# Weight sums and closing steps of a second layer, placed beside other stages

**Profiler page.** How to read it: one execution, slowest core, us unless ns; L and a number is a source line. 1 busy time by engine, 2 the same in 40 slices (tenths; PEclk the granted TensorE clock), 3 DMA queues, 4 the chain that set the end, 5 groups by cost and what they waited for, 6 DMA issues and landing times.

```text
span 1655.6 us, 19005 instructions; the slowest of 8 cores (1637.6 to 1655.6 us)
## 1 busy us (share of the span) xinstructions
PE 1363.6 (82%) x6466; PEld 608.7 (37%) x6466; DVE 1008.9 (61%) x902; ACT 845.9 (51%) x736; POOL 59.3 (4%) x108
## 2 busy tenths in 40 slices
PE   1689997999999999987999585133999999999727
PEld 0344443443333333333434243121444444444303
DVE  3884546349999999832364678787434545421346
ACT  4543454249999999711154678888323223223231
POOL 0000001000000000000000000000001001011000
PEclk9899999999999999998999787555999999999868
DMA  9773867436666666298337844243647668659898
GB/s 295 242 240 132 242 206 238 138 112 196 201 199 192 195 197 203 88 230 158 64 70 197 203 147 146 101 164 135 222 152 250 233 229 280 228 168 292 280 288 256
DMA packets 97022, 323.33 MB, mean 195 GB/s; under 512 B 9488, under 2 KB 17680, under 8 KB 74080
## 3 DMA queue, kind: packets, MB, share of 16 engines
q1 hardware_dynamic: 56064, 224.41, 42.3%
q0 software_dynamic: 17024, 55.65, 14.2%
q10 hardware_dynamic: 23840, 42.07, 6.8%
HBM read 283.56 MB, written 56.62 MB: 205 GB/s over the span
## 4 chain that ended last, share of the span: by engine, by line
PE 49%; DMA 18%; issue 12%; DVE 12%; ACT 7%; SPq 1%; ACTq 1%; POOL 0%; DVEq 0%; POOLq 0%
PE pm L1077 20%; PE pm L919 11%; DMA zb<-S2sc 6%; PE pm L1003 5%; PE pm L1050 4%; DVE d L744 3%; PE pm L988 3%; DMA row<-S1sc 3%; DMA WgB<-Wg 3%; DMA xt<-x_sh 2%; PE pm L966 2%; DMA w1f<-w1blk 2%; DMA ssc<-sev 1%; ACT k2T L567 1%; PE pm L1065 1%
## 5 line engine op out<-in xcount | busy, mean ns | idle before, releaser
L1077 PE MATMUL pm<-sg,k2T 128*128 128x512 bf16 x2048 | 449.8, 383 | 41.9 <-ACT sg L604 40.5
L919 PE MATMUL pm<-sl,k1T 128*128 128x512 bf16 x2048 | 467.4, 385 | 12.8 <-ACT k1T L487 12.8
L1077 PEld LDWEIGHTS pm<-sg,k2T 128*128 128x128 bf16 x2048 | 201.8, 99 | 289.7 <-issue 53.2
L919 PEld LDWEIGHTS pm<-sl,k1T 128*128 128x128 bf16 x2048 | 196.1, 99 | 281.1 <-issue 66.7
L604 ACT ACTIVATE sg<-w2f 128x2048 bf16<-128x2048 f32 x62 | 118.3, 1909 | 238.2 <-PE pm L1077 231.0
L854 DVE TENSOR_REDUCE aw<-w2f 128x1 f32<-128x2048 f32 x64 | 145.7, 2285 | 139.1 <-DMA w2f<-w2blk 139.1
L1065 PE MATMUL pm<-eyeb_t,k2c 128*128 128x128 bf16 x512 | 54.7, 285 | 125.4 <-DVE k2c L846 97.1
L430 ACT ACTIVATE sl<-w1f 128x2048 bf16<-128x2048 f32 x64 | 121.1, 1901 | 19.8 <-DMA w1f<-w1blk 12.8
L1050 PE MATMUL pm<-WoB,yfB 128*128 128x512 bf16 x512 | 119.1, 397 | 10.5 <-ACT sev L547 9.5
L1003 PE MATMUL pm<-xnT_ow,WgB 128*128 128x512 bf16 x512 | 116.4, 387 | 13.6 <-DMA WgB<-Wg 13.6
L630 DVE TENSOR_REDUCE aw<-w1f 128x1 f32<-128x2048 f32 x48 | 109.2, 2276 | 0.1
(11 more groups left out here) (109 smaller groups left out, 1302.5 us busy)
## 6 DMA issues: line engine op xcount, KB each, us to landing
w1f<-w1blk SPq DMA_DIRECT2D x80, 1024.0 KB, 7.2
w2f<-w2blk SPq DMA_DIRECT2D x64, 1024.0 KB, 5.2
S1sc<-ev ACTq DMA_DIRECT2D x128, 256.0 KB, 5.0
row<-S1sc SPq DMA_DIRECT2D x32, 1024.0 KB, 7.4
w2f<-w2blk POOLq DMA_DIRECT2D x16, 1024.0 KB, 9.7
xt<-x_sh POOLq DMA_DIRECT2D x8, 1024.0 KB, 7.4
WgB<-Wg POOLq DMA_DIRECT2D x16, 512.0 KB, 9.1
WoB<-Wo POOLq DMA_DIRECT2D x4, 2048.0 KB, 24.7
```

The source lines that it names most:

```text
L919: m = e.matmul(bank(n % 4), k1T[:, k * TOWN + t * 128:k * TOWN + (t + 1) * 128], sl_of(ib)[:, k * 512:(k + 1) * 512], start=(k == 0), stop ...
L1077: m = e.matmul(bank(t), k2T[t][:, ic * 128:(ic + 1) * 128], sg2[q % 4][:, c * 512:(c + 1) * 512], start=(ic == 0), stop=(ic == 63))
```

**Old kernel.**

| | us |
|---|---|
| median of 3 runs (1651.62 to 1671.26) | 1652.72 |
| the profiled execution, its own time | 1657.18 |
| its span on the slowest core, 7 | 1655.6 |
| spans of the 8 cores | 1637.6 to 1655.6 |
| TensorE busy (matmul) over the span | 1363.6 (82%) |
| VectorE busy | 1008.9 (61%) |
| ScalarE busy | 845.9 (51%) |
| chain that ended last: TensorE | 49% |
| chain that ended last: DMA, of which the loads of zb | 18%, 6% |

**Computes.**

```python
def activation_quant(x):
    scale = 127.0 / clip(max(abs(x), axis=-1), 1e-5)
    return clip(round(x * scale), -128, 127) / scale

def weight_quant(w):
    return sign(w) * mean(abs(w))          # one mean over the whole matrix

def bit_linear(x, w, b, dim_in):
    x_q = activation_quant(simple_rms_norm(x, dim_in))
    return einsum('bsd,od->bso', x_q, weight_quant(w)) + b

# recurrent layer: s = ((y + xn * Dp) * sigmoid(xn @ Wg + bg)) @ Wo, y from a scan
h = gelu(bit_linear(xn, w1, b1, 2048))      # w1: 8192 x 2048
f = bit_linear(h, w2, b2, 8192)             # w2: 2048 x 8192
out = x + s * silu(f)
```

**Modification.** Three things move. The sums of |w2| of blocks 48 to 63 are taken in the gate stage, one a step, from three load buffers w2e of their own. The extra loads for sums in the second layer are of blocks 32 to 47, beside passes 0 and 1, so that all sums are in before pass 2. Closing tiles 0 to 23 run beside passes 2 and 3: ScalarE does one SiLU behind each sign of blocks 36 to 59. They have three zb buffers instead of six, and two each for s and x instead of four; tiles 24 to 31 are closed in the buffers zb8.

```diff
-    for q in range(64):
-        ORDER2.append((q, True, q < 48))
-        if 16 <= q < 48 and q % 2:
-            ORDER2.append((48 + (q - 16) // 2, False, True))
+    for q in range(32):
+        ORDER2.append((q, True, True))
+        if q % 2:
+            ORDER2.append((32 + q // 2, False, True))
+    ORDER2 += [(q, True, False) for q in range(32, 64)]
...
+        w2e = [sb(f"w2e{i}", (38 + 8 * i) * KB, 2048, F32) for i in range(3)]
+
-        zb = [sb(f"zb{i}", at * KB, 512, F32) for i, at in enumerate((110, 112, 114, 116, 122, 124))]
-        sin = [sb(f"sin{i}", (126 + 2 * i) * KB, 512, F32) for i in range(4)]
-        xin = [sb(f"xin{i}", (134 + 2 * i) * KB, 512, F32) for i in range(4)]
+        zb = [sb(f"zb{i}", at * KB, 512, F32) for i, at in enumerate((110, 112, 114))]
+        sin = [sb(f"sin{i}", at * KB, 512, F32) for i, at in enumerate((116, 122))]
+        xin = [sb(f"xin{i}", at * KB, 512, F32) for i, at in enumerate((124, 4))]
...
+        def z_place(v):
+            return zb[v % 3] if v < 24 else zb8[v - 24]
...
         # SyncE, behind the loads of row for t = 0
+                if t == 0:
+                    for j in range(16):
+                        if j >= 3:
+                            e.wait_ge(abs2e, j - 2)
+                        e.dma_start(out=w2e[j % 3][:], in_=w2_hbm[48 + j]).then_inc(w2e_in[j % 3], 16)
...
         # SyncE, final_loads(v)
-                if v == 0:
-                    for i in range(8):
-                        e.wait_ge(S2_out[i], 16 * 3)
                 if db < 3:
-                    if v >= 6:
-                        e.wait_ge(o_out[v % 6], 16 * (v // 6))
-                    e.dma_start(out=zb[v % 6][:], in_=S2_hbm[v]).then_inc(z_in[v % 6], 16)
-                    if v >= 4:
-                        e.wait_ge(ms_done, v - 3)
+                    e.wait_ge(S2_out[v % 8], 16 * (db + 1))
+                    if v >= 3:
+                        e.wait_ge(o_out[v % 3], 16 * (v // 3))
+                    e.dma_start(out=zb[v % 3][:], in_=S2_hbm[v]).then_inc(z_in[v % 3], 16)
+                    if v >= 2:
+                        e.wait_ge(ms_done, v - 1)
...
-                if 4 <= v < 24:
-                    e.wait_ge(ax_done, v - 3)
+                if 2 <= v < 24:
+                    e.wait_ge(ax_done, v - 1)
...
-            for v in range(32):
+            for v in range(24):
                 final_loads(v)
-                if v >= 3:
-                    store_out(v - 3)
-            for v in range(29, 32):
+                if v >= 2:
+                    store_out(v - 2)
+            store_out(22)
+            store_out(23)
+            for v in range(24, 32):
+                final_loads(v)
+            for v in range(24, 32):
                 store_out(v)
...
         # ScalarE, before the first Square that writes k2T0
+                    if c == 0 and t == 0:
+                        e.wait_ge(abs2e, 16)
...
         # ScalarE, behind the sign of block q
-                    if q >= 53:
-                        for v in (2 * (q - 53), 2 * (q - 53) + 1):
-                            silu(v)
+                    if 36 <= q < 60:
+                        silu(q - 36)
...
         # VectorE, in the gate's step c
                 e.tensor_mul(yfB[:, c * TOWN:(c + 1) * TOWN], sf[:], gt[:]).then_inc(yf_done, 1)
+                e.wait_ge(w2e_in[c % 3], 16 * (c // 3 + 1))
+                e.reduce_sum(out=aw1[:, 112 + c:113 + c], in_=w2e[c % 3][:], axis=AX.X,
+                             apply_absolute_value=True).then_inc(abs2e, 1)
...
         # VectorE, second layer: sums to block 18, spill(0), the other sums, spill(1), the scale; then
             for v in range(32):
                 db, t = v // 8, v % 8
+                if v == 15:
+                    spill(2)
...
-                if v >= 1:
+                if v % 24 >= 1:
                     times_s(v - 1)
-                if v >= 2:
+                if v % 24 >= 2:
                     plus_x(v - 2)
...
         # GpSimd
             spill(0)
-            spill(1)
-
-            for q in range(48, 51):
+            for q in range(32, 35):
                 w2_load(PLACE2[q])
             e.wait_ge(al2_v, 1)
...
+            spill(1)
+            for q in range(35, 51):
+                w2_load(PLACE2[q])
             spill(2)
             for q in range(51, 64):
                 w2_load(PLACE2[q])
```

More of the change, by code:

```diff
@@ L126, in build_program @@
     PLACE2 = {q: i for i, (q, sign, _) in enumerate(ORDER2) if sign}
-    LAST_SUM = max(i for i in range(len(ORDER2)) if ORDER2[i][2])
     def sums_upto(q):
@@ L256, in build_program @@
         b2_in = [S(f"b2_in{i}") for i in range(2)]
-        z_in = [S(f"z_in{i}") for i in range(6)]
-        s_in = [S(f"s_in{i}") for i in range(4)]
-        xf_in = [S(f"xf_in{i}") for i in range(4)]
+        z_in = [S(f"z_in{i}") for i in range(3)]
+        s_in = [S(f"s_in{i}") for i in range(2)]
+        xf_in = [S(f"xf_in{i}") for i in range(2)]
         s8_in, x8_in = [S(f"s8_in{i}") for i in range(8)], [S(f"x8_in{i}") for i in range(8)]
         fz_done, si_done, ms_done, ax_done = S("fz_done"), S("si_done"), S("ms_done"), S("ax_done")
-        o_out = [S(f"o_out{i}") for i in range(6)]
+        o_out = [S(f"o_out{i}") for i in range(3)]
+        o8_out = S("o8_out")
+        w2e_in, abs2e = [S(f"w2e_in{i}") for i in range(3)], S("abs2e")
         block = ctx.enter_context(nc.Block())
@@ L272, in w2_ready @@
         def w2_ready(i):
-            first = PLACE2[48]
+            first = PLACE2[32]
             if i < first:
@@ L277, in w2_ready @@
             return w2p_in[i % 3], 16 * ((i - first) // 3 + 1)
+        def z_place(v):
+            return zb[v % 3] if v < 24 else zb8[v - 24]
         def s_place(v):
-            return sin[v % 4] if v < 24 else sin8[v - 24]
+            return sin[v % 2] if v < 24 else sin8[v - 24]
         def x_place(v):
-            return xin[v % 4] if v < 24 else xin8[v - 24] if v < 28 else xin[v - 28]
+            return xin[v % 2] if v < 24 else xin8[v - 24] if v < 28 else (xin + sin)[v - 28]
         def s_ready(v):
-            return (s_in[v % 4], 16 * (v // 4 + 1)) if v < 24 else (s8_in[v - 24], 16)
+            return (s_in[v % 2], 16 * (v // 2 + 1)) if v < 24 else (s8_in[v - 24], 16)
         def x_ready(v):
-            return (xf_in[v % 4], 16 * (v // 4 + 1)) if v < 24 else (x8_in[v - 24], 16)
+            return (xf_in[v % 2], 16 * (v // 2 + 1)) if v < 24 else (x8_in[v - 24], 16)
         def gate_banks(c):
@@ L394, in store_out @@
                 e.dma_start(out=out_hbm[(v % 8) * 128:(v % 8 + 1) * 128, (v // 8) * 512:(v // 8 + 1) * 512],
-                            in_=zb[v % 6][:]).then_inc(o_out[v % 6], 16)
-            for i in range(PLACE2[48]):
+                            in_=z_place(v)[:]).then_inc(o_out[v % 3] if v < 24 else o8_out, 16)
+            for i in range(PLACE2[32]):
                 if i >= 3:
@@ L407, in _ @@
                     b2_load(1)
-            for v in range(32):
+            for v in range(24):
                 final_loads(v)
-                if v >= 3:
-                    store_out(v - 3)
-            for v in range(29, 32):
+                if v >= 2:
[5 more added lines that the diff above has]
+            for v in range(24, 32):
                 store_out(v)
-            for b in range(6):
-                e.wait_ge(o_out[b], 16 * (6 if b < 2 else 5))
+            for b in range(3):
+                e.wait_ge(o_out[b], 16 * 8)
+            e.wait_ge(o8_out, 16 * 8)
         @block.scalar
@@ L593, in silu @@
                 e.wait_ge(fz_done, v + 1)
-                e.activation(out=zb[v % 6][:], in_=zb[v % 6][:], func=AF.Silu).then_inc(si_done, 1)
+                e.activation(out=z_place(v)[:], in_=z_place(v)[:], func=AF.Silu).then_inc(si_done, 1)
             for db in range(4):
@@ L617, in _ @@
                         e.activation(out=zb8[v % 8][:], in_=bank(t), func=AF.Copy).then_inc(ev2_act, 1)
-            for v in range(22, 32):
+            for v in range(24, 32):
                 silu(v)
@@ L847, in _, with spill @@
                                         scalar1=MAGIC, scalar2=None, op0=ALU.subtract).then_inc(q2_done, 1)
[L849 to L859, removed]
+            def spill(db):
                 for t in range(0, 8, 2):
@@ L868, in _, with abs_sum2 @@
                     e.tensor_copy(zb8[v % 8][:], bank(t)).then_inc(ev2_dve, 1)
+            def abs_sum2(i):
+                q = ORDER2[i][0]
+                e.wait_ge(*w2_ready(i))
+                e.reduce_sum(out=aw1[:, 64 + q:65 + q], in_=w2f[i % 3][:], axis=AX.X,
+                             apply_absolute_value=True).then_inc(abs2, 1)
+            first = len(sums_upto(18))
+            for i in sums_upto(18):
+                abs_sum2(i)
+            spill(0)
+            for i in sums_upto(32)[first:]:
+                abs_sum2(i)
+            e.wait_ge(abs2, 48)
+            e.wait_ge(abs2e, 16)
```

(27 more changed lines are left out.)

**Effect.** Slower: a run takes 5.1% more time than it did.

The changed kernel takes 1746.63 us (median of 4 runs) against 1655.24 us: slower, by a ratio of 1.0507 with a 95% interval from 1.0376 to 1.0638. The profiled execution took 1735.75 us; its slowest core is core 2, with a span of 1734.0 us.

The account below looks back on a forecast made before the run. Closing tiles in series, 12.5 us against 7.0 a block, were to starve TensorE: 1392, 22 tiles to 1667, then signs, matmuls (30) and tail (8) make 1713; roughly 10 for the gate gives 1723, 1720 as measured, range 1665 to 1775.

Parts of the forecast that it names:

- the ring of load, steps and store: Second layer, closing tiles: with three zb buffers, load, VectorE's steps and store run in series, 12.5 us a tile against 7.0.
- TensorE starves because signs stand behind SiLUs on ScalarE: Second layer: ScalarE puts each sign behind a SiLU, so TensorE lacks work for two passes; no separate size given.
- The gate: Gate stage: VectorE's first extra sum waits for a load queued behind row loads lasting until 738; roughly 10 us lost.
- The sum, on the scale of the profile: Whole kernel: second layer ending at 1713 plus roughly 10 us lost earlier makes 1723, or 1720 as the median is measured.
- The SiLU of tile 1: Second layer: comes some 34 blocks into the layer, at 1392 us.
- The 22 tiles behind it: Second layer, closing: 22 more tiles at 12.5 us each, ending at 1667.
- The last four signs: End of second layer: four signs still to come after closing ends at 1667, put at about 8 us.
- 128 matmuls: End of second layer: TensorE's last 128 matmuls take 30 us.
- the tail: End of kernel, behind the last matmul: 8 us, against 11 us in the kernel before.
- The gain that I granted the idea: End of second layer: if closing keeps pace, some 40 us idle and 3 us tail go, about 1615 us; faster 0.06.

**Why the prediction was right.**

Forecast was a slower kernel, 1720 us, range 1665 to 1775; it measures 1746.6.

- **Main cause, foretold: the ring of load, steps and store.** With three buffers a closing tile's load waits for an older tile's store to land, that store for VectorE's steps, and those for the load before. I put a tile at 12.5 us against 7.0 of a block. A typical turn measured 11.9: 2.45 us to the issue of the store, 4.98 to its landing and 4.51 to that of the load. The mean of 20 tiles was 12.5, but only with one turn of 27.5 us in it, so that exact agreement is partly luck. When the landing of the store alone was taken out of this ring, with buffers and bytes as they were, a tile took 8.5 us and the kernel 1658.2 us, level with the kernel before (ratio 1.0019, against 1.0507 of the changed kernel). That the DMA engines stood idle for 0.43 of the time from 1420 to 1534 us, in which TensorE's waits for signs set in, and moved 262 GB/s once the dependency was gone, shows a ring of waits and not a lack of throughput. The Trainium skill, page "Perfetto Trace Analysis", section "Optimization Strategy", reads the same gap repeating on the engine that should be saturated as a possible lack of buffer memory. The trace shows such a gap, TensorE waiting 1.9 to 4.7 us ahead of eleven blocks; but with the memory as it was a tile took 8.5 us once a buffer's life ended earlier. The ring has one more link that no run cut: VectorE's order has the sum of tile v-2 behind the first step of tile v, so the store of v-2 waits for the load of v. Whether moving that sum forward would open the ring too was not tried.
- **TensorE starves because signs stand behind SiLUs on ScalarE: foretold.** It waited 56 us for signs. What the kernel would take with signs freed from the SiLUs was not tried.
- **The gate: right in kind, mis-sized.** I expected 10 us, taking the first extra load to land about when the row loads ahead of it were issued, 738 us. It landed at 764, since these loads, 36.3 us to landing in the median, and those of Wg and Wo were still under way on DMA engines busy for 0.98 of the time; VectorE stood for 47 us, TensorE for 31, and the projection began 23 us late on the core that ended last, and 11 to 38 us late over all. With the 16 extra loads and sums left out the kernel took 1708.2 instead of 1735.8 us (ratio 1.0357).
- **The sum, on the scale of the profile: 1723 foretold, 1734.0 measured.** The SiLU of tile 1 ran 16 us later than foretold (1418 against 1392 and 10 of the gate), most of it the gate's. The 22 tiles behind it took 266 us instead of 275. The last four signs, put at about 8 us, took 13, as the last block of w2 was loaded only when the first of them had freed a buffer. 128 matmuls took 30 us as foretold, and the tail 7 instead of 8. These errors partly cancel: the sum is off by 11 us, single terms by up to 16.
- **Not foreseen: 30 us in which TensorE waits for VectorE at the turn of the passes,** since emptying the banks had its place between closing tiles 14 and 15. It looks like a cause and is none: when the banks were emptied two tiles earlier the wait fell to 10.6 us, waits for signs grew by 17, and the kernel took 1740.2 us against 1735.8.
- **The gain that I granted the idea was not shown.** I had put the idle time and tail that the early closing spares at some 43 us, if closing kept pace. With the ring opened a tile still took 8.5 us, more than a block, and the kernel was only level with the one before. With the gate's 16 loads and sums left out as well it took 1635.4 us, 1% less than before, but that kernel does less work.

**What to carry to other kernels.**

Work that goes beside a busy engine must keep its pace as a chain, not as a sum of busy times: add up landing of load, steps and landing of store along the reuse of one buffer, and see how many tiles the ring holds; here it held one, at about 12 us, where a look at throughput promised room. Before asking for more buffers, ask which write ends a buffer's life: putting a result into another operand's buffer took a landing out of the ring at no cost in memory. And an extra task in an engine's program order waits for its own data in front of everything behind it, so it should stand where its load has surely landed, not where the engine has time (moving it was not tried here).

**What the runs showed that I had not expected.**

- An empty stretch doesn't make a transfer short: beside no loads of w2, with DMA engines busy for 0.38 of the time, a store of 256 KB took 3.6 us to land and a load 2.6, and the ring still needed 8.8 us.
- Issued behind 8 MB of other loads in its queue, a load of 1 MB took 28 us to land; the median of all sixteen in the gate was 8.8.
- TensorE runs slower between short waits: from 1484 to 1531 us, after 3.5 to 4.7 us of waiting each, blocks of 32 matmuls took 8.4 to 8.8 instead of 7.0 us, and the granted clock, a mean over its two levels of 1.2 and 2.4 GHz, was 0.86 of full speed there, against 0.98 in pass 0 of the kernel before. From 1600 to 1684 us, where it was 0.84, blocks took 7.1 to 9.9 us after waits of 1.9 to 4.6. That it cost nothing here, since the ring set the pace, is argued and not tried.
